# Gated cross-attention with product-key experts: the expert loop's gather, selection and finish put in another order

## The edit

Six things are moved; the arithmetic stays as it was.

1. TensorE: gather(t+1) goes ahead of combine(t), and the take-offs of its last quarters go one place forward each, the first pair ahead of scatter(t, 0).
2. VectorE: select_z(t+1) is no longer the start of step t+1 but stands inside top_experts(t+2) of step t, between the shift of the best scores and the index search. In step -1 the masks of tile 0 stand there instead, and select_z(0) follows at the end.
3. ScalarE: tanh_act(t+1) goes to the end of step t, behind take_z and exp_best, ahead of numbers(t+2); a step begins with the silus.
4. finish(t-1) goes into weights(t).
5. gather_bank becomes (6, 3, 4, 7).
6. The waits that guard the banks are fitted to this; combine, layer_down and turn_by_token still share bank 2.

```diff
-        gather_bank = lambda t: (5, 6, 7, 4) if at(t, B - 1) else (5, 6, 7, 5)
+        gather_bank = lambda t: (5, 6, 7, 4) if at(t, B - 1) else (6, 3, 4, 7)
...
             def experts(t):                                  # ScalarE
-                if there(t):
-                    tanh_act(t)
                 if there(t + 2):
                     silu_up(t + 2, 0)
                     silu_up(t + 2, 1)
...
                     take_by_k(t + 1)
+                    part_z(t + 1, 1, 2)
+                    part_z(t + 1, 1, 3)
...
                 if there(t):
                     take_wt(t, 0)
                 if there(t + 1) and not at(t, B - 2):
-                    part_z(t + 1, 1, 2)
-                    part_z(t + 1, 1, 3)
+                    part_z(t + 1, 2, 2)
+                    part_z(t + 1, 2, 3)
                 if there(t):
                     take_wt(t, 1)
-                if there(t + 1) and not at(t, B - 2):
-                    part_z(t + 1, 2, 2)
-                    part_z(t + 1, 2, 3)
-                if there(t + 2):
-                    exp_best(t + 2)
+                if at(t, -1):
+                    exp_best(1)
                 if there(t + 1) and not at(t, B - 2):
                     for q in range(4):
                         take_z(t + 1, q)
-                if there(t + 2):
+                if at(t, -1):
+                    numbers(1)
+                elif there(t + 2):
+                    exp_best(t + 2)
+                if there(t + 1):
+                    tanh_act(t + 1)
+                if there(t + 2) and not at(t, -1):
                     numbers(t + 2)
...
-            def top_experts(t):
+            def top_experts(t, meanwhile=lambda: None):
...
+                meanwhile()
                 for h in range(NH):
                     last = dve.max_index(pick[:, h, :], best[:, h, :], sums[:, h, :, :].rearrange("p a b -> p (a b)"))
...
                 link(dve.scalar_tensor_tensor(wt[:, :], act_tanh[:, :], 1.0, act_in[:, :], ALU.add, ALU.mult), lambda: meanwhile(1))
+                if there(t - 1) and not at(t, B - 1):
+                    finish(t - 1)
...
             def experts(t):                                  # VectorE
                 if there(t):
-                    select_z(t)
                     weights(t, lambda i: mask_k(t, i))
...
-                    top_experts(t + 2)
+                    top_experts(t + 2, lambda: first_masks() if at(t, -1) else select_z(t + 1))
                 if at(t, -1):
-                    mask_rows(0)
-                    mask_hi(0)
+                    select_z(0)
+                if at(t, B - 2):
+                    select_z(B - 1)
                 if at(t, B - 1):
-                    finish(t - 1)
-                if there(t) and not at(t, B - 2):
-                    finish(t)
+                    finish(B - 2)
+                    finish(B - 1)
+
+            def first_masks():
+                mask_rows(0)
+                mask_hi(0)
...
-                reuse(pe, "z_low_ready", 4 * (t - 1))
+                reuse(pe, "z_got_ready", 4 * t - 5)          # layer_up
...
-                reuse(pe, "wt_e_ready", 4 * (t - 1) if at(t, B - 1) else 4 * t)
+                if not at(t, B - 1):
+                    reuse(pe, "wt_e_ready", 4 * t - 2)
                 for q in range(4):
                     if q == 3 and not at(t, B - 1):
-                        pe.wait_ge(s("z_got_ready"), 4 * t + 1)
+                        reuse(pe, "wt_e_ready", 4 * t - 1)
...
                     turn_by_token(t + 1)
+                    take_off(t + 1, 0, 2)
+                    take_off(t + 1, 0, 3)
...
                 if there(t):
                     scatter(t, 0)
                 if there(t + 1) and not at(t, B - 2):
-                    take_off(t + 1, 0, 2)
-                    take_off(t + 1, 0, 3)
+                    take_off(t + 1, 1, 2)
+                    take_off(t + 1, 1, 3)
                 if there(t):
                     scatter(t, 1)
                 if there(t + 1) and not at(t, B - 2):
-                    take_off(t + 1, 1, 2)
-                    take_off(t + 1, 1, 3)
+                    gather(t + 1)
                 if there(t):
                     combine(t)
-                if there(t + 1) and not at(t, B - 2):
-                    gather(t + 1)
```

More of the change, by code:

```diff
@@ L592, in experts @@
                     take_by_k(t + 1)
+                    part_z(t + 1, 1, 2)
+                    part_z(t + 1, 1, 3)
                 if at(t, B - 2):
-                    for part, q in ((1, 2), (1, 3), (2, 2), (2, 3)):
-                        part_z(B - 1, part, q)
+                    part_z(B - 1, 2, 2)
+                    part_z(B - 1, 2, 3)
                     for q in range(4):
@@ L1111, in turn_by_token @@
                     pe.wait_ge(s("hp_ready"), 2 * (t + 2))
+                else:
+                    pe.wait_ge(s("y_ready"), B - 2)
                 for i in range(3):
@@ L1181, in experts @@
                     turn_by_token(t + 1)
+                    take_off(t + 1, 0, 2)
+                    take_off(t + 1, 0, 3)
                 if at(t, B - 2):
-                    for part, q in ((0, 2), (0, 3), (1, 2), (1, 3)):
-                        take_off(B - 1, part, q)
+                    take_off(B - 1, 1, 2)
+                    take_off(B - 1, 1, 3)
                     gather(B - 1)
```

## What the kernel has to compute

```python
h = silu(x_norm @ W_up.T + b_up)              # 256 -> 1024
h = h @ W_down.T + b_down                     # 1024 -> 128
sim = q(h) . keys                             # 2 sides, 8 heads, 45 keys
scores, idx = top_k(sim, 8)                   # top 8 of each side and head
all_scores = sx[..., :, None] + sy[..., None, :]
sc, pk = top_k(all_scores, 8)                 # top 8 of the 64 sums
indices = take(ix * 45 + iy, pk)              # 64 experts of 2048 per token
z = einsum('btd,bthkd->bthk', h, down_embed[indices])
z = silu(z * softmax(sc))
out = einsum('bthk,bthkd->btd', z, up_embed[indices])
x = x + tanh(g_ffn) * out
```

## The kernel as it stood

| | |
|---|---|
| device time, median of 3 runs | 482.44 us (479.62 to 485.76) |
| profiled execution, its time | 482.34 us |
| its span in the trace | 480.6 us |
| busy: PE, PEld, DVE, ACT, POOL | 396.3, 328.3, 327.8, 210.3, 46.3 us |
| chain that ended last, by engine | PE 55%, DVE 19%, issue 12%, ACT 10% |
| mean granted clock of TensorE | 0.875 |

### Profiler output for the unedited kernel

One profiled execution on the slowest core, in us unless ns is written; L12 is line 12 of the kernel. 1 busy time (PEld: TensorE's weight loads), 2 busy tenths in 40 slices (PEclk: granted clock), 3 DMA queues, 4 the chain that ended last, 5 costly groups with the idle time before them and its releaser, 6 DMA issues.

```text
span 480.6 us, 15425 instructions
## 1 busy us (share of the span) xinstructions
PE 396.3 (82%) x6296; PEld 328.3 (68%) x6316; DVE 327.8 (68%) x1152; ACT 210.3 (44%) x452; POOL 46.3 (10%) x56
## 2 busy tenths in 40 slices
PE   0886989988989975387979798998999989967777
PEld 0554768666757863376778697796788787856676
DVE  4877687797676288687638928948958868675510
ACT  1225255535543537155337427447356366364110
POOL 2533033213312000000000000000000000000000
PEclk9996799899889998587789599799799798897597
DMA  7251260000000003310140040050050050040000
GB/s 236 63 148 24 82 187 23 0 16 16 0 0 1 2 2 131 145 80 3 25 166 3 3 189 0 0 187 0 0 187 0 1 186 0 15 173 3 3 15 12
DMA packets 14665, 27.98 MB, mean 58 GB/s; under 512 B 4770, under 2 KB 12964, under 8 KB 13476
## 3 DMA queue, kind: packets, MB, share of 16 engines
q1 hardware_dynamic: 14628, 27.46, 16.7%
HBM read 26.28 MB, written 1.18 MB: 57 GB/s over the span
## 4 chain that ended last, share of the span: by engine, by line
PE 55%; DVE 19%; issue 12%; ACT 10%; DMA 1%; SPq 1%; POOL 1%; ACTq 0%; DVEq 0%; POOLq 0%
PE bank L1158 15%; PE wide L1127 8%; PE wide L1149 8%; PE bank L1076 4%; ACT h_t L506 3%; ACT area L563 2%; PE bank L974 2%; PE wide L957 2%; DVE qk_bits L679 2%; PE bank L929 2%; PE wide L1097 2%; DVE smax L698 2%; ACT L506 2%; DVE area L856 2%; DVE z_k L857 2%
## 5 line engine op out<-in xcount | busy, mean ns | idle before, releaser
L1158 PE MATMUL bank<-up_sb,area 128*128 128x256 f32 x256 | 72.5, 452 | 3.7 <-ACT area L563 3.7
L1158 PEld LDWEIGHTS bank<-up_sb,area 128*128 128x128 f32 x256 | 59.0, 234 | 19.1 <-issue 4.8
L553 ACT ACTIVATE area<-wide 64x256 f32<-64x256 f32 x64 | 24.2, 379 | 71.3 <-PE wide L1127 70.9
L1127 PE MATMUL wide<-area 128*128 128x32 bf16 x1536 | 40.4, 178 | 12.8 <-DVE area L831 9.3
L1127 PEld LDWEIGHTS wide<-area 128*128 128x128 bf16 x1536 | 40.0, 97 | 14.3 <-DVE area L831 9.6
L522 ACT ACTIVATE area<-wide 128x512 bf16<-128x512 f32 x72 | 40.9, 610 | 5.5 <-PE wide L1104 4.8
L1149 PEld LDWEIGHTS wide<-wt_hi,area 64*128 64x128 bf16 x2688 | 35.9, 96 | 10.4 <-issue 6.5
L1149 PE MATMUL wide<-wt_hi,area 64*128 64x16 bf16 x2688 | 37.5, 168 | 5.7 <-issue 3.9
L846 DVE TENSOR_TENSOR area<-lo_hi_k,iota_row 128x2048 bf16<-128x2048 bf16 x32 | 39.0, 1218 | 1.5 <-PE bank L1149 1.5
L957 PE MATMUL wide<-area 128*128 128x512 f32 x64 | 37.0, 711 | 3.1 <-POOL area L386 3.1
L856 DVE TENSOR_TENSOR area<-area,pick_hi 128x1024 f32<-128x1024 f32 x8 | 9.8, 1226 | 42.8 <-ACT area L553 42.8
(11 more groups left out here) (158 smaller groups left out, 723.1 us busy)
## 6 DMA issues: line engine op xcount, KB each, us to landing
area<-lo_scratch SPq DMA_DIRECT2D x8, 2048.0 KB, 7.5
up_sb<-up SPq DMA_DIRECT2D x1, 2048.0 KB, 9.8
x<-x SPq DMA_DIRECT2D x1, 1024.0 KB, 5.9
area<-x_t SPq DMA_DIRECT2D x8, 128.0 KB, 2.0
wup_sb<-w_up_t SPq DMA_DIRECT2D x1, 1024.0 KB, 5.1
down_sb<-down_t SPq DMA_DIRECT2D x1, 1024.0 KB, 5.2
out<-y_out SPq DMA_DIRECT2D x8, 128.0 KB, 7.0
area<-w_kv SPq DMA_DIRECT2D x1, 512.0 KB, 3.8
```

What stands on the lines that cost most here:

```text
L1127: last = mm(bank[gather_bank(t)[q]][:, j * 2 * EC:(j + 1) * 2 * EC].rearrange("p (s q c) -> p s q c", q=4, c=4), pick_r[:, pair, :], z_par ...
L1158: last = mm(bank[2][:, 0:D], wt_e[:, c, :], up_sb[:, c, :], start=c == 0, stop=c == EC - 1)
```

## On the chip

New time over old: 0.956, so faster.

The changed kernel takes 465.69 us (median of 4 runs, 460.04 to 468.05) against 483.88 us (4 runs, 479.62 to 485.76): a ratio of 0.956, 95% interval 0.942 to 0.969. Forecast were 466, range 457 to 476, and "faster". That the median meets the forecast to the microsecond is chance, since single runs differ by 8 us. The profiled execution took 463.63 us with a span of 461.9, for which the prediction's sum had 464.0.

What follows compares the result with a forecast made beforehand. Two rings bound the step: TensorE's own work, and gather, select, table, silu, down. D of step 2 at 283.4 plus three steps of 31.6 gives 378.2; adding 40.0, 45.8 and 1.7 gives 465.7 us, range 457 to 476.

Steps and rivals of the forecast that it cites:

- The binding ring: Loop step: from the down projection through gather, select, search, numbers, table load and silus to the next; 31.1 us.
- TensorE's ring: Loop step: TensorE's own work through scatter, gather, combine, layer_up and inner products; 30.6 to 32.2 us.
- D: Start of the down projection in a step, the point from which the prediction counts times.
- under 0.7: Loop steps: a sign that the forecast is right, TensorE's wait ahead of the down projection under 0.7 us.
- the second ring: Loop step: the path over gather, VectorE's select and search, and ScalarE's silus to the down projection; 31.1 us.
- rival 3: Clock stays down from the second scatter half through the whole combine, 14.4 us each; time 501.8 us; chance 0.05.
- Step -1: Ahead of the expert steps: earlier first masks, first gather at 197.0 instead of 200.18, D at 210.35 instead of 212.84.
- Steps 0 and 1: Code runs for the first time and TensorE stops for instructions; gather and combine done 23.2 us behind S0 in both.
- S0: The first scatter half on TensorE in a step; put at D + 6.9 in the loop.
- Rival 1: First passes give nothing, since code stops grow by what the order saves; time 472.6 us; chance 0.20.
- Rival 2: Every pass of the loop stops for code, as the first does; time 479.8 us, no change; chance 0.07.
- The last gather: Behind step 5's D: starts at D + 40.0, released by the row masks; TensorE by itself ready at D + 38.3.

## Looking back

### Why the prediction held, and where it did not

**The binding ring: right.** The ring over gather, select and search was put at 31.1 and measured 31.24, piece by piece within 0.25 us; the largest deviation is the hand-over to the select, 1.07 for 0.82. Shown by the search made longer, and by the select taken out of it.

**TensorE's ring: too long.** It was put at 30.6 to 32.2, and I took 31.6 for the step, near the middle of 31.1 and 32.2. It is 30.2: from D to the combine 17.7 as predicted, but combine and inner products are 7.0 and 5.5, measured between starts, where 7.2 and 5.6 stood as the lowest. So the combine is at the fast end, the wait ahead of D is 1.0 and not half a microsecond, and my mark "under 0.7" failed. The step is 0.4 shorter than I took it and not more: the second ring holds it at 31.2, and the rest of what TensorE saves stands as wait ahead of D.

**The clock: right for the combine.** It comes back in the gather; rival 3 fell. That the order does this is shown by the combine put ahead again (9.76 us, 0.50 at its start).

**Step -1: right in kind, 0.7 us short.** The first gather came at 196.65 for 197.0, D of step 0 at 209.68 for 210.35.

**Steps 0 and 1: the weakest terms.** From D to S0 step 0 took 6.92 us, where I put 8.55 in the belief that the down projection would again run slowly; in the repeat of the changed kernel it did (3.33 us behind a wait of 2.40, D to S0 8.56). The stops of code, one price of 23.2 us for both steps, were 237.78 - 216.60 = 21.2 in step 0 and 274.68 - 251.25 = 23.4 in step 1. That step 1 met its 23.2 is luck: its gather ended at S0 + 16.4 for 14.8, and the combine took 7.0 us instead of the 8.4 that the 23.2 had left for it, although I leant to 7.2 elsewhere. The sum also let TensorE's own ring set these two steps; it was the ring over the selection, and TensorE waited 1.04 and 0.99 us ahead of D of steps 1 and 2. The shorter terms less these waits put D of step 2 at 281.19 for 283.4. Rival 1 fell in step 0, which gained 7.3 us; step 1 gained 0.4, close to what that rival says. From S0 until gather and combine are both done, the stops marked issue went from 5.9 to 2.8 us in step 0 and from 3.1 to 4.8 in step 1. In step 0 of the kernel before, the gather behind the combine had stopped for 2.77 us, so the combine had not let the code catch up as fully as the prediction says.

**No stops in later passes: right.** Rival 2 fell; the new code of step 5 shows what it would have cost, 4.0 us. The Trainium skill, "Runtime: NRT & Kernel Launch", section "Instruction fetch mechanics", lets a branch out of the window held fetch again: no later pass here shows it, while 5 packets more for one pass written out (0.08 MB) agree with its block of 16 KiB. The section calls the fetch mostly hidden; in code that runs for the first time the stops of 0.6 to 1.85 us here stand in the open.

**The tanh and the silu table.** The load ends at 341.71 and the first silu starts at 341.72: against the drain of 1.38 us that the Trainium skill, "ScalarE: Activation LUTs", section "What ACT_TABLE_LOAD costs", adds, the row shows 0.01 us (and 0.02 between numbers and the load). The 2.7 us that the page would have added did not come.

**The last gather: right.** Put at D + 40.0 and released by the row masks, it came at D + 40.84 with [4.17 <-DVE area L835]; lo_bf was at D + 27.6 for 27.5, and the landing took 8.0 us for 7.5. The tail is 45.9 for 45.8.

**finish: right.** y_ready at 343.49 is D + 30.8 for 30.7, ahead of the next D by 0.5.

So the total fits in part because errors cancel: two terms came out shorter (2.2 us up to D of step 2, 0.8 over the three loop steps), two longer (0.8 at the last gather, 0.1 behind it), and the span came out 2.1 us below the forecast. What the sum didn't ask is what each move is worth alone: with the selection and tanh put behind the search and the exp early, the kernel is 12.4 us faster than the changed one (463.56 - 451.15), so that these moves, and the exp's place behind take_z, cost part of what TensorE's order gains.

Open: what in the second scatter half lets the clock fall; why it stays up behind waits of 2.44 and even 2.94 us and falls behind one of 2.45; how much the new places of the take-offs, of finish and of the gather's banks are worth, which no run took apart; and what makes the stretch behind the last gather differ by 2.6 us between runs of like code.

### What to carry to other kernels

Sum each ring of a pipelined step apart, and ask of every part of a change which ring it stands in: here the reordering of TensorE shortened both, while the selection put in the middle of an in-order engine's search tied that search to the gather and made its ring the longer one (31.2 against 30.2; with the selection behind the search TensorE sets the step). A wait placed in an in-order stream is paid by all that is queued behind it (here numbers, lo_bf and the next masks), so put the instruction that waits behind those that needn't. Where the clock falls ahead of dear f32 matmuls, see whether other matmuls that are ready and lose nothing at the lower level can stand between.

### What the hardware showed that I had not expected

- A wait of TensorE can cost clock beyond its own length, but its length alone does not decide: the down projection took 2.05 us behind waits of 0.99 to 1.73, 2.19, 2.44 and 2.94 us (the last in step 0 with the search made twice), and 2.97, 3.33, 3.68 and 3.78 us behind 2.03, 2.40, 2.45 and 7.70.
- The lower level of the clock does not cost every matmul the same: the gather took 5.00 us with half of it at 0.50 and 4.99 at 1.00 throughout, the f32 combine 8.80 us with its start at 0.50 and 7.15 at 1.00.
- Writing one pass of TensorE's loop out costs about 4 us in that pass, by stops of 0.6 to 1.3 us in scatter and gather, and shifts the stops in the code behind it (the stretch behind the last gather took 49.2 us instead of 45.9).
- The same program reaches the expert steps at times that differ by 4 us (187.0 and 191.1), as much as some edits of this study are worth (3.0 for the place of the first masks); distances from an event inside the trace tell more here than totals.
